# Sturm counts by bisection: two rows of the recurrence at a time, and another way to add up the sign changes

## The diff under test

Rows of the recurrence obey v[r+1] = (d[r] + lam) v[r] + e[r] v[r-1]. Before, each row was four operations of 32 elements (one multiply-add for each of the two terms and each side). Now a function `coefficients` forms, for a whole window, the four coefficients that take two neighbouring rows to the next two, and each pair of rows is one product of 256 elements (`terms`) and one sum of 128. The rescaling every 8 rows is as it was. The signs are taken of the odd rows alone (33 of them); each even row is compared with the odd row ahead of it and behind it, and the two sets of changes are added, then halved by five sums, where before one reduction with a strided input added them.

```diff
-                for r in range(WIN):
-                    i = WIN - 1 - r
...
-                    for c, d_ in enumerate((dwin[:, r:r + 1], dwin1[:, i:i + 1])):
-                        if r or c:
-                            lp.reached(lp.n - 1)
-                        lp.post(e.scalar_tensor_tensor(out=tm[:, c, :], in0=lam, scalar=d_, in1=LINES[:, r + 1, c, :],
-                                                       op0=ALU.add, op1=ALU.mult))
-                    for c, e_ in enumerate((ewin[:, r:r + 1], ewin1[:, i:i + 1])):
-                        lp.reached(lp.n - 1)
-                        lp.post(e.scalar_tensor_tensor(out=LINES[:, r + 2, c, :], in0=LINES[:, r, c, :], scalar=e_,
-                                                       in1=tm[:, c, :], op0=ALU.mult, op1=ALU.add))
-                    if r % BODY == BODY - 1:
...
-                lp(e.tensor_scalar(SIDE, LINES[:, 1:WIN + 2], 0.0, None, ALU.is_ge))
-                lp(e.tensor_tensor(CHG, SIDE[:, 1:WIN + 1], SIDE[:, 0:WIN], ALU.not_equal))
-                e.tensor_copy(LINES[:, 0:2], LINES[:, WIN:WIN + 2])
-                lp(e.tensor_reduce(cw, CHG.rearrange("p r c s -> p c s r"), AX.X, ALU.add))
-                lp(e.tensor_tensor(ct, ct, cw, ALU.add))
+                coefficients(e, lp)
+                for m in range(WIN // 2):
+                    now, then = LINES[:, 2 * m + 2:2 * m + 4, :], LINES[:, 2 * m:2 * m + 2, :]
+                    lp(e.tensor_tensor(terms, COEF[:, m], then.unsqueeze(2).to_broadcast([P, 2, 2, 2 * TS]), ALU.mult))
+                    lp(e.tensor_tensor(now, terms[:, 0], terms[:, 1], ALU.add))
+                    if (2 * m + 2) % BODY == 0:
...
+                changes(e, lp)
```

```diff
+        def coefficients(e, lp):
...
+            for c in range(2):
+                e.tensor_copy(COEF[:, :, 0, 0, sides[c]], spread(turned[1][c], 0))
+                d_ = turned[0][c].rearrange("p (m o) -> p m o", o=2).unsqueeze(3).to_broadcast([P, HALF_W, 2, TS])
+                ins_ = e.tensor_tensor(COEF[:, :, 1, :, sides[c]], d_, over, ALU.add)
+            lp(ins_)
+            e.tensor_tensor(COEF[:, :, 0, 1, :], COEF[:, :, 1, 1, :], COEF[:, :, 0, 0, :], ALU.mult)
+            lp(e.tensor_tensor(COEF[:, :, 1, 1, :], COEF[:, :, 1, 1, :], COEF[:, :, 1, 0, :], ALU.mult))
+            for c in range(2):
+                ins_ = e.tensor_tensor(COEF[:, :, 1, 1, sides[c]], COEF[:, :, 1, 1, sides[c]], spread(turned[1][c], 1), ALU.add)
+            lp(ins_)
+
+        def changes(e, lp):
+
+            n = WIN // 2
+            lp(e.tensor_scalar(SIDE, LINES[:, 1:WIN + 2:2, :], 0.0, None, ALU.is_ge))
+            e.tensor_copy(LINES[:, 0:1, :], LINES[:, WIN:WIN + 1, :])
+            for k in range(2):
+                ins_ = e.scalar_tensor_tensor(out=CHG[k], in0=LINES[:, 2:WIN + 2:2, :], scalar=0.0, in1=SIDE[:, k:n + k, :],
+                                              op0=ALU.is_ge, op1=ALU.not_equal)
+            lp(ins_)
+            e.tensor_copy(LINES[:, 1:2, :], LINES[:, WIN + 1:WIN + 2, :])
+            lp(e.tensor_tensor(CHG[0], CHG[0], CHG[1], ALU.add))
+            while n > 1:
+                n //= 2
+                lp(e.tensor_tensor(CHG[0][:, 0:n, :], CHG[0][:, 0:n, :], CHG[0][:, n:2 * n, :], ALU.add))
+            lp(e.tensor_tensor(ct, ct, CHG[0][:, 0, :], ALU.add))
```

More of the change, by code:

```diff
@@ L1000, in program @@
         TS = T * SHIFTS
-        LINES = arena[:, 0:(WIN + 2) * 2 * TS].rearrange("p (r c s) -> p r c s", c=2, s=TS)
-        CHG = arena[:, 3 * SLOT:3 * SLOT + WIN * 2 * TS].rearrange("p (r c s) -> p r c s", c=2, s=TS)
-        SIDE = arena[:, 5 * SLOT:5 * SLOT + (WIN + 1) * 2 * TS].rearrange("p (r c s) -> p r c s", c=2, s=TS)
+        LINES = arena[:, 0:(WIN + 2) * 2 * TS].rearrange("p (r q) -> p r q", q=2 * TS)
+        COEF = arena[:, 3 * SLOT:3 * SLOT + 4 * WIN * TS * 2 // 2].rearrange("p (m k o q) -> p m k o q", k=2, o=2, q=2 * TS)
@@ L1004, in program @@
+        SIDE = arena[:, 8 * SLOT + 1024:8 * SLOT + 1024 + (WIN // 2 + 1) * 2 * TS].rearrange("p (r q) -> p r q", q=2 * TS)
+        CHG = [x[:, :, :].rearrange("p t n -> p (t n)")[:, 0:WIN // 2 * 2 * TS].rearrange("p (r q) -> p r q", q=2 * TS)
+               for x in (adjT, eye)]
         bi = arena[:, 8 * SLOT:8 * SLOT + 2 * WIN + 16 * TS]
         dwin1, ewin1 = bi[:, 0:WIN], bi[:, WIN:2 * WIN]
-        tm, mg, ct, cw = (bi[:, 2 * WIN + k * 2 * TS:2 * WIN + (k + 1) * 2 * TS].rearrange("p (c s) -> p c s", c=2)
-                          for k in range(4))
@@ L1008, in program, with spread @@
-        ab = bi[:, 2 * WIN + 8 * TS:2 * WIN + 12 * TS].rearrange("p (r c s) -> p r c s", r=2, c=2)
+        mg, ct, tm = (bi[:, 2 * WIN + k * 2 * TS:2 * WIN + (k + 1) * 2 * TS] for k in range(3))
+        ab = bi[:, 2 * WIN + 8 * TS:2 * WIN + 12 * TS].rearrange("p (r q) -> p r q", r=2)
+        terms = arena[:, 7 * SLOT:7 * SLOT + 8 * TS].rearrange("p (k o q) -> p k o q", k=2, o=2)
         en = bi[:, 2 * WIN + 12 * TS:2 * WIN + 16 * TS].rearrange("p (k s) -> p k s", s=TS)
-        def sturm_vector(e):
[L1016 to L1019, removed]
+        def coefficients(e, lp):
+            HALF_W = WIN // 2
+            lam = nlam[:, :, :].rearrange("p t s -> p (t s)")
+            over = lam.unsqueeze(1).unsqueeze(1).to_broadcast([P, HALF_W, 2, TS])
+            turned = (dwin, dwin1[:, ::-1]), (ewin, ewin1[:, ::-1])
+            sides = [slice(c * TS, (c + 1) * TS) for c in range(2)]
+            def spread(row, o):
+                return row[:, o::2].unsqueeze(2).to_broadcast([P, HALF_W, TS])
+            for c in range(2):
[8 more added lines that the diff above has]
+            lp(ins_)
@@ L1020, in sturm_vector @@
+        def sturm_vector(e):
+            lp = Steps(e, q_p)
+            e.memset(LINES[:, 0, :], 0.0)
+            e.memset(LINES[:, 1, :], 1.0)
+            lp(e.memset(ct, 0.0))
+            e.sem_clear(q_p)
             with e.Fori(0, N // 2 // WIN) as jj:
@@ L1026, in sturm_vector @@
                 lp(e.tensor_copy(ewin1, e2n[:, bass.ds(b0 + 1, WIN)]))
-                for r in range(WIN):
-                    i = WIN - 1 - r
-                    for c, d_ in enumerate((dwin[:, r:r + 1], dwin1[:, i:i + 1])):
-                        if r or c:
-                            lp.reached(lp.n - 1)
-                        lp.post(e.scalar_tensor_tensor(out=tm[:, c, :], in0=lam, scalar=d_, in1=LINES[:, r + 1, c, :],
-                                                       op0=ALU.add, op1=ALU.mult))
-                    for c, e_ in enumerate((ewin[:, r:r + 1], ewin1[:, i:i + 1])):
-                        lp.reached(lp.n - 1)
-                        lp.post(e.scalar_tensor_tensor(out=LINES[:, r + 2, c, :], in0=LINES[:, r, c, :], scalar=e_,
-                                                       in1=tm[:, c, :], op0=ALU.mult, op1=ALU.add))
-                    if r % BODY == BODY - 1:
-                        lp.reached(lp.n)
-                        pair = LINES[:, r + 1:r + 3, :, :]
-                        lp(e.scalar_tensor_tensor(out=ab, in0=pair, scalar=-1.0, in1=pair, op0=ALU.mult, op1=ALU.max))
+                coefficients(e, lp)
[4 more added lines that the diff above has]
+                    if (2 * m + 2) % BODY == 0:
+                        lp(e.scalar_tensor_tensor(out=ab, in0=now, scalar=-1.0, in1=now, op0=ALU.mult, op1=ALU.max))
                         lp(e.scalar_tensor_tensor(out=mg, in0=ab[:, 0], scalar=1e-30, in1=ab[:, 1],
@@ L1046, in sturm_vector @@
                         lp(e.reciprocal(mg, mg))
-                        lp(e.tensor_tensor(pair, pair, mg.unsqueeze(1).to_broadcast([P, 2, 2, TS]), ALU.mult))
-                lp(e.tensor_scalar(SIDE, LINES[:, 1:WIN + 2], 0.0, None, ALU.is_ge))
-                lp(e.tensor_tensor(CHG, SIDE[:, 1:WIN + 1], SIDE[:, 0:WIN], ALU.not_equal))
-                e.tensor_copy(LINES[:, 0:2], LINES[:, WIN:WIN + 2])
-                lp(e.tensor_reduce(cw, CHG.rearrange("p r c s -> p c s r"), AX.X, ALU.add))
-                lp(e.tensor_tensor(ct, ct, cw, ALU.add))
+                        lp(e.tensor_tensor(now, now, mg.unsqueeze(1).to_broadcast([P, 2, 2 * TS]), ALU.mult))
+                changes(e, lp)
                 e.sem_clear(q_p)
             lp = Steps(e, q_p)
-            p2, p1, s2, s1 = LINES[:, 0, 0], LINES[:, 1, 0], LINES[:, 0, 1], LINES[:, 1, 1]
+            (p2, s2), (p1, s1) = ((LINES[:, r, 0:TS], LINES[:, r, TS:2 * TS]) for r in range(2))
+            tm0, tm1 = tm[:, 0:TS], tm[:, TS:2 * TS]
             m = N // 2
@@ L1062, in sturm_vector @@
             lp(e.tensor_tensor(en[:, 0], en[:, 0], en[:, 1], ALU.add))
-            e.tensor_tensor(tm[:, 0], ct[:, 0], ct[:, 1], ALU.add)
+            e.tensor_tensor(tm0, ct[:, 0:TS], ct[:, TS:2 * TS], ALU.add)
             lp(e.tensor_tensor(en[:, 1], en[:, 0], en[:, 3], ALU.mult))
-            lp(e.scalar_tensor_tensor(out=tm[:, 1], in0=en[:, 1], scalar=0.0, in1=tm[:, 0], op0=ALU.is_lt, op1=ALU.add))
```

(3 more changed lines are left out.)

## The program it belongs to

```python
deg = jnp.sum(A, axis=0) + jnp.sum(A, axis=1) - jnp.diagonal(A)
d_inv_sqrt = jnp.where(deg > 0, jax.lax.rsqrt(deg), 0.0)
L_norm = d_inv_sqrt[:, None] * (jnp.diag(deg) - A) * d_inv_sqrt[None, :]
_, U = jnp.linalg.eigh(L_norm)
agg = jnp.einsum('mn,bnd->bmd', U.T, features)
out = jax.nn.relu(agg @ W1 + b1) @ W2 + b2
return jnp.einsum('nm,bmd->bnd', U, out)
# second layer, independent of U: eight steps of
ax = jnp.einsum('nm,bmd->bnd', adj_mx, h)
h = h + dt * (alph * 0.5 * (ax - h) + h @ w_eff - h + x0)
```

## Baseline

| | us |
|---|---|
| median of 3 runs (4977.78 to 4987.62) | 4982.89 |
| the profiled execution: its own time | 4976.85 |
| its span | 4974.7 |
| DVE busy | 3229.5 |
| PE busy | 3884.7 |

### Its profile

How to read it: one execution, slowest core, us unless ns; L and a number is a source line. 1 busy time by engine, 2 the same in 40 slices (tenths; PEclk the granted TensorE clock), 3 DMA queues, 4 the chain that set the end, 5 groups by cost and what they waited for, 6 DMA issues and landing times. The chain is left out here.

```text
span 4974.7 us, 89987 instructions
## 1 busy us (share of the span) xinstructions
PE 3884.7 (78%) x27514; PEld 2578.9 (52%) x27514; DVE 3229.5 (65%) x13802; ACT 1268.7 (26%) x4340; POOL 1297.0 (26%) x5439
## 2 busy tenths in 40 slices
PE   6459999999999999999999989995000047778887
PEld 2248888877777666666654444542000043444444
DVE  4555555555555555567779999999999942345545
ACT  1212222222222333333332212221000001145555
POOL 0025555565556666653330000000000000000000
PEclk9779999999999999999999999998555569978878
DMA  1000000000000000000000000000000000000000
GB/s 40 21 21 2 2 2 2 2 2 2 2 2 2 2 2 2 2 1 2 1 1 1 1 0 1 0 1 1 0 0 0 7 0 3 0 7 7 6 8 9
DMA packets 29965, 20.66 MB, mean 4 GB/s; under 512 B 2672, under 2 KB 28784, under 8 KB 29552
## 3 DMA queue, kind: packets, MB, share of 16 engines
q1 hardware_dynamic: 29552, 15.80, 1.1%
HBM read 11.61 MB, written 4.19 MB: 3 GB/s over the span
## 5 line engine op out<-in xcount | busy, mean ns | idle before, releaser
L314 PE MATMUL bank<-below,ones 128*128 128x320 f32 (+2 forms) x1274 | 518.9, 489 | 0.0
L203 PEld LDWEIGHTS bank<-QX,v_col 128*128 128x128 f32 x2550 | 323.2, 189 | 311.7 <-DVE QX L504 293.4
L908 PE MATMUL bank<-junk,fm 128*128 128x512 f32 x1024 | 460.3, 592 | 0.0
L1937 PE MATMUL bank<-stats,ones 128*128 128x1 f32 x2 | 0.6, 348 | 564.8 <-DVE stats L1265 564.8
L203 PE MATMUL bank<-PW 128*128 128x128 f32 (+13 forms) x2978 | 437.8, 282 | 1.2 <-DVE PW L534 0.4
L203 PE MATMUL bank<-QX,v_col 128*128 128x128 f32 x2550 | 412.3, 291 | 20.0 <-ACT v_col L289 5.6
L203 PEld LDWEIGHTS bank<-PW 128*128 128x128 f32 x2978 | 381.9, 190 | 48.8 <-DVE PW L534 44.4
L203 PE MATMUL bank<-sc,ones 128*128 128x128 f32 x1532 | 334.6, 300 | 34.6 <-ACT arena L276 24.1
L331 PE MATMUL bank<-X,arena 128*2 128x128 f32 x7392 | 322.1, 275 | 21.1 <-DVE X L551 8.0
L478 DVE RECIPROCAL sc<-bank 128x1 f32<-128x1 f32 x383 | 64.6, 169 | 398.5 <-PE bank L203 398.5
L908 PEld LDWEIGHTS bank<-junk,fm 128*128 128x128 f32 x1024 | 194.6, 190 | 244.9 <-issue 244.9
(11 more groups left out here) (475 smaller groups left out, 8942.2 us busy)
## 6 DMA issues: line engine op xcount, KB each, us to landing
xs<-in_x SPq DMA_DIRECT2D x32, 256.0 KB, 2.9
out_dram<-arena SPq DMA_DIRECT2D x16, 256.0 KB, 2.3
adj<-in_adj SPq DMA_DIRECT2D x1, 1024.0 KB, 5.8
junk<-in_level_masks SPq DMA_DIRECT2D x1, 896.0 KB, 4.6
arena<-in_L_gnn_alpha_train SPq DMA_DIRECT2D x1, 256.0 KB, 2.9
arena<-in_L_gnn_b SPq DMA_DIRECT2D x4, 64.0 KB, 5.7
arena<-in_L_gnn_W SPq DMA_DIRECT2D x1, 192.0 KB, 2.3
w1raw<-in_L_gnn_W SPq DMA_DIRECT2D x1, 128.0 KB, 4.9
```

What stands on the lines that cost most here:

```text
L203: return e.matmul(o, weights, m, **kw)
L314: e.matmul(bank[7][:, 0:width], ones[:, :], below[:, 0, 0:width], start=True, stop=True)
L908: mm = e.matmul(bank[4 + k][:, :], hN[:, k, t, :], BT[:, t, :], start=False, stop=(t == T - 1))
L1937: e.matmul(bc[:, 0:1], ones[:, :], stats[:, 0:1], start=True, stop=True).then_inc(s_lm, 1)
```

## Expected

DVE's bisection and twist were taken to bound the kernel. Net 6.8 us a window over eight windows gives 54 us, plus 5.6 for the first count: about 60 us saved, 4923 us predicted, 8 in 10 between 4895 and 4955.

## Timing with the edit

Change in run time: -1.6%.

The changed kernel takes 4903.1 us (median of 4 runs, 4894.6 to 4907.2), the kernel before 4982.5: a ratio of 0.9838 (95% interval 0.9821 to 0.9855), 79 us less. The profiled spans are 4892.7 and 4974.7 us.

A forecast was written before the change was run, and what follows sets the result against it.

The forecast's parts named there:

- DVE sets the end here: After the tridiagonal reduction the kernel waits for DVE's bisection and twist, PE standing empty; DVE savings after the grid reach the end.
- The first count gives only 5.6 us: First of three counts: PE's three diffusion-layer groups before the grid's transposes end 5.6 us before it is ready, capping its gain.
- The pairs and the coefficients: Per window of the bisection: 32 pairs at 0.79 us replace 64 rows, 17.8 us saved; the coefficients add 13.6 us.
- The line through the operations of 128 and 1024 elements: Price of DVE operations by size: 0.29 us for 128 elements, 0.43 for 256, 1.2 for 1024, 2.3 for 2048.
- the old rows: Recurrence before the change: four overlapping small operations a row, 0.67 us a row, 64 rows a window.
- The slower outcome that the forecast named: Each of 64 serial operations a window takes 0.2 us more, operands being broadcast and strided; about 5030 us; slower given 0.04.
- The counting: Counting in each bisection window falls from 14.4 to 11.8 us, 2.6 us saved.
- the signs of the odd rows: First operation of the new counting in each window, priced at 1.2 us, where the old signs took 2.3.

## Afterwards

### Why the forecast held, and which of its terms were wrong

**The main cause.** The forecast was 60 us less, from a lighter bisection on DVE; measured were 79. The main cause is the new recurrence: two rows cost two wide operations (0.79 us) in place of eight small ones (1.35 us), and 32 such pairs a window (18 us saved) more than pay for the coefficients (13.4 us a window). From the first copy of a window to its signs, the eight windows of the second and third count take 405.9 us, 447.9 before: 42.0 of the 79.1 us that the bisection lost. The new recurrence also makes the loop body shorter, 127 instructions in the trace in place of 311, which is worth 18.1 us more. The new counting gives 13.2 us in these eight windows, and the whole first count 5.9. With the old counting put back alone the bisection was still 66.7 us shorter than before (842.6 against 909.3); with the old recurrence put back alone it was only 10.0 us shorter, and the kernel took 4962.1 us, 0.9971 of the time before, against 0.9838 for the whole change.

**How much of it was luck.** The measured time lies within the forecast's range, but not every step held. The recurrence gave 8 us more than forecast and the counting 8 less, and it is chance that these two cancel. The shorter return of the loop, 18.1 us, was no part of the forecast; the range (down to 4895 us) was wide enough to take it in.

**DVE sets the end here: right.** PE finishes its groups near 3417 us and then waits 487.8 us for the first value behind the twist, 564.8 before. What DVE saves in the two later counts reaches that point whole.

**The first count gives only 5.6 us: right, 5.9 measured.** DVE was ready for the grid 34 us sooner after the start of the bisection (257.5 us against 291.4), and then waited 29.0 us for PE, 1.4 before, since PE's program has three groups of the second layer ahead of the transposes. With two groups ahead the wait was 1.4 us again, the bisection was 27.7 us shorter, and the kernel took 4869.9 us: what the first count had lost was this wait.

**The pairs and the coefficients: right in kind, somewhat low in size.** The line through the operations of 128 and 1024 elements (0.29 and 1.22 us) gave 0.79 us a pair, and the trace shows it. The Trainium skill ("VectorE: DVE Perf Modes", in the section on the TRN2 errata) has (N+151)/0.96 ns for the fp32 sum of two tensors; by that, 256 elements are estimated at 424 ns, and this case's trace agrees with 426. The forecast left 4.2 us a window for pairs and coefficients together, and 5.2 came (42.0 over 8). The coefficients took 13.4 us, 13.6 in the forecast. The rest of the difference lies in the old rows, which over the eight windows ran at 0.68 us each (56.0 us a window from the copies to the signs, less 0.6 for the copies and 11.9 for eight rescalings, over 64) where 0.67 was reckoned, and in pairs at a little under 0.79. The slower outcome that the forecast named asked for 0.2 us more in each of these operations, because their operands are broadcast and strided; at 426 and 294 ns they lie on the line, and it did not come.

**The counting: mis-sized.** Forecast was a saving of 2.6 us a window, measured 1.65. The term that failed is the signs of the odd rows, priced at half the time of the old signs because they are half as many; they took 2.35 us, as long as before. The stride alone is not the cause: with 32 rows at the same stride, the last row taken by itself, they took 1.23 us. In the trace the slow operation reads 33 rows of 64 numbers and writes one run of 2112; the fast one reads 32 rows and writes one run of 2048; and a third, in the kernel before with windows of 32 rows in place of 64, reads and writes one run of 2112 and took 1.26 us. The Trainium skill ("VectorE: DVE Perf Modes", "What auto-detection actually checks") says that a one-source operation in SBUF runs two elements at a time when the outermost dimensions of source and destination are both even or equal. The three cases agree: 33 against 2112 is neither both even nor equal, 32 against 2048 is both even, and 2112 against 2112 is equal. The Trainium skill ("VectorE: DVE Perf Modes", "The perf-mode tier table") has 1227 ns for 2048 fp32 numbers, and the trace agrees with 1227.

**The return of the loop: not priced, and the largest miss.** The forecast summed operations and took the jump back as unchanged. From the last addition of a window to the first copy of the next it fell from 3.4 to 0.84 us, and the jump into another pass lost 2.8 us as well. Together that is 18.1 us, all but a microsecond of the 19 that the forecast was short. It is the length of the body and nothing in its arithmetic: the kernel before with windows of 32 rows, 163 instructions a body, idled 0.75 us at a return in place of 3.2, and the changed kernel with the old recurrence, 318 instructions, had 3.1 us again. What DVE waits for is its own instructions. In the kernel before, 2.7 to 3.0 us pass at each return between the jump and DVE's next instruction, and in each of these nine stretches one packet of 8 KB starts on the instruction queue that keeps step with DVE's loop, 0.9 to 1.2 us behind the jump, and lasts 0.3 to 0.5 us. In the changed kernel the same stretch is 0.2 to 0.3 us and holds no packet. Over the whole bisection this queue moved 56 packets before and 3 after, 4 with windows of 32 rows, and 56 with the old recurrence put back. The Trainium skill ("Runtime: NRT & Kernel Launch", "Instruction fetch mechanics") says that most engines hold 512 instructions, refilled in blocks of 16 KiB (256 instructions), and that a taken branch to a target outside the two blocks held must wait for a fetch. The trace agrees that a jump can stall on a fetch, but not with these sizes: the packets are 8 KB, and a body of 311 instructions, well under 512, was fetched anew each turn, 5 packets in the turn that ends with the return at 3089 us. Here the measurement decides. Bodies of 120, 127, 128 and 163 instructions had short returns, and bodies of 311 and 318 long ones; how a body between 163 and 311 would do was not tried.

### What to carry to other kernels

A chain of small dependent operations on VectorE can be shortened by a transfer over two steps, if the coefficients for many steps are made in wide operations; price it by the interval between starts, not by the busy time, as four overlapping operations began 0.16 us apart while each was busy 0.25. Before summing the gain, look at who else releases the stage: of the 34 us by which DVE was sooner at the grid, 28 reached the end only when the other engine's program order was moved to match. Count the instructions of a loop's body, read the idle time at its return, and look for packets of the instruction queue in it. Give a one-source operation that reads strided rows an even number of them.

### What the runs showed of the hardware that was not expected

- At the jump back of its loop DVE idled 3.1 us or more with bodies of 311 and 318 instructions, and 0.6 to 0.75 us on average with bodies of 120 to 163. In each long stop one packet of 8 KB started on the instruction queue, in none of the short ones. In the body of 318 another stop, up to 2.1 us, stood two copies behind the jump, with a packet in seven of eight.
- A comparison of one tensor with a constant took 2.35 us for 33 strided rows of 64 numbers written to one run (1.1 ns a number), 1.23 us for 32 such rows (0.6 ns), and 1.26 us for 33 rows that touch each other, read and written as one run.
